# Two blocks of a transformer fused into one program, the layers of the second run inside the first

**Profiler page.** How to read it: one execution, slowest core, us unless ns; L and a number is a source line. 1 busy time by engine, 2 the same in 40 slices (tenths; PEclk the granted TensorE clock), 3 DMA queues, 4 the chain that set the end, 5 groups by cost and what they waited for, 6 DMA issues and landing times. The chain is left out here.

```text
span 2671.7 us, 43839 instructions
## 1 busy us (share of the span) xinstructions
PE 2369.4 (89%) x15787; PEld 2038.9 (76%) x15787; DVE 1763.0 (66%) x4599; ACT 1172.5 (44%) x2884; POOL 788.8 (30%) x1083
## 2 busy tenths in 40 slices
PE   3999999999999999999999656979797979797987
PEld 2888888888888888888888545767676767676765
DVE  5777777777777777777777555565656565656553
ACT  4555555555555555555555332323232323232321
POOL 1222222222222222222222122424242424242422
PEclk9999999999999999999999867999999999999999
DMA  5111112102111111121111220000000000000000
GB/s 181 48 48 72 48 48 72 46 35 79 49 72 47 46 67 48 48 72 49 72 48 48 93 77 15 1 17 1 17 1 17 1 17 1 17 1 16 1 9 8
DMA packets 47062, 110.40 MB, mean 41 GB/s; under 512 B 4864, under 2 KB 24192, under 8 KB 46720
## 3 DMA queue, kind: packets, MB, share of 16 engines
q1 hardware_dynamic: 46848, 107.60, 11.0%
HBM read 31.04 MB, written 8.39 MB: 15 GB/s over the span
## 5 line engine op out<-in xcount | busy, mean ns | idle before, releaser
L238 POOL TENSOR_SCALAR attention_probs<-attention_probs,attention_inverse 128x128 f32<-128x128 f32 (+3 forms) x516 | 273.1, 536 | 1059.6 <-DVE attention_inverse L505 1042.5
L420 ACT ACTIVATE attention_probs<-attention_probs,attention_lowest 128x128 f32<-128x128 f32 (+3 forms) x516 | 290.4, 564 | 320.4 <-DVE attention_lowest L499 320.3
L426 ACT ACTIVATE attention_probs_t_hi<-attention_turned 128x128 fp32r<-128x128 f32 (+3 forms) x514 | 220.5, 436 | 124.7 <-PE attention_turned L290 124.6
L511 DVE TENSOR_TENSOR attention_probs_t_lo<-attention_turned,attention_probs_t_hi 128x128 fp32r<-128x128 f32 (+3 forms) x514 | 237.9, 484 | 20.3 <-ACT attention_probs_t_hi L426 20.0
L1392 DVE SCALAR_TENSOR_TENSOR block_one_hidden<-block_one_hidden,block_one_gate_bank 128x512 f32<-128x512 f32 x136 | 93.2, 685 | 238.2 <-ACT block_one_hidden L1202 238.0
L1202 ACT ACTIVATE block_one_hidden<-block_one_gate_bank 128x512 f32<-128x512 f32 x136 | 81.2, 597 | 374.7 <-PE block_one_gate_bank L1065 374.5
L290 PE MATMUL attention_turned<-attention_ident,attention_probs 128*128 128x128 f32 x1283 | 224.5, 281 | 21.1 <-POOL attention_probs L238 5.9
L488 DVE TENSOR_SCALAR attention_probs<-attention_scores 128x128 f32<-128x128 f32 (+3 forms) x516 | 227.0, 481 | 0.8 <-PE attention_scores L280 0.6
L1080 PE MATMUL block_one_out<-block_one_down_hi,block_one_hidden_lo 128*128 128x256 f32 x544 | 164.1, 302 | 65.1 <-DVE block_one_hidden_lo L1402 64.4
L290 PEld LDWEIGHTS attention_turned<-attention_ident,attention_probs 128*128 128x128 f32 x1283 | 148.8, 140 | 90.9 <-POOL attention_probs L238 70.5
L263 PE MATMUL attention_proj<-attention_xt_hi,attention_w_stage_a 128*128 128x512 f32 x520 | 180.0, 407 | 42.3 <-POOL attention_distance L224 42.2
(11 more groups left out here) (216 smaller groups left out, 7088.9 us busy)
## 6 DMA issues: line engine op xcount, KB each, us to landing
attention_w_stage_a<-attention_w_qk SPq DMA_DIRECT2D x65, 512.0 KB, 2.9
attention_w_stage_b<-attention_w_qk SPq DMA_DIRECT2D x65, 512.0 KB, 2.9
attention_split_raw<-in_w_heads SPq DMA_DIRECT2D x16, 512.0 KB, 4.3
attention_xt_raw<-in_x_t SPq DMA_DIRECT2D x9, 512.0 KB, 5.0
attention_y_tokens<-in_x_tokens SPq DMA_DIRECT2D x8, 512.0 KB, 6.2
y_scratch<-attention_y_tokens SPq DMA_DIRECT2D x8, 512.0 KB, 3.2
block_one_x<-y_scratch SPq DMA_DIRECT2D x8, 512.0 KB, 3.8
out_result<-block_one_masked_scores SPq DMA_DIRECT2D x8, 512.0 KB, 2.9
```

Of the source, the lines that this page charges most:

```text
L238: pool.tensor_scalar(p, p, inverse[:, slot * T + t:slot * T + t + 1], 1.0, ALU.mult, ALU.mult).then_inc(probs_ready, 1)
L420: act.activation(p, p, ACT.Exp, bias=low[:, c:c + 1], scale=-1.0, accum_out=total[:, c:c + 1]).then_inc(exp_done, 1)
L426: act.activation(pt[HI][:, 0:t + 1, t * P:(t + 1) * P], turned[t % 2][:, 0:WIDTH[t]].rearrange("p (c n) -> p c n", c=t + 1), ACT.Copy).the ...
L511: dve.tensor_tensor(dst[LO], turned[t % 2][:, 0:WIDTH[t]].rearrange("p (c n) -> p c n", c=t + 1), dst[HI].bitcast(F32), ALU.subtract).then ...
```

**Timings so far.**

| | before |
|---|---|
| time, median of 3 runs (lowest to highest) | 2669.49 us (2667.82 to 2673.2) |
| time of the profiled execution | 2673.51 us |
| its span | 2671.7 us |
| PE busy | 2369.4 us (89%) |
| DVE busy | 1763.0 us (66%) |
| ACT busy | 1172.5 us (44%) |
| POOL busy | 788.8 us (30%) |
| mean granted clock of TensorE | 0.968 |

**Reference program.**

```python
scores = jnp.einsum('bqhd,bkhd->bhqk', q, k) / math.sqrt(DH)
scores = jnp.clip(scores, -1024.0, 1024.0)
scores = scores + _alibi_mask(H, s, s)[None]
attn = jax.nn.softmax(scores.astype(jnp.float32), axis=-1).astype(q.dtype)
...
out = jnp.einsum('bln,nk->blk', x, weight) * scale
...
out = out * jnp.minimum(max_norm / o_norm, 1.0)
...
inter = jnp.einsum('bhcd,bhde->bhce', qi * q_decay[None, :, :, None], kv)
scores = jnp.einsum('bhcd,bhsd->bhcs', qi, ki) * dmask[None]
intra = jnp.einsum('bhcs,bhse->bhce', scores, vi)
kv_new = r_C[None, :, None, None] * kv + jnp.einsum('bhcd,bhce->bhde', ki * k_decay[None, :, :, None], vi)
...
cur = jax.nn.silu(gate) * up @ down_proj[e].T
out = out + cur * combine[:, e:e + 1]
...
out = out + jax.nn.sigmoid(x @ shared_gate_w.T) * shared
```

**Change tried.** One program holds both blocks. The layers of block one for batch b-1 are cut into 58 steps and one of them is put after each of the slots 3 to 60 of the 112 slots of attention of batch b (14 slots for each pair of heads); attention's own work keeps its order. The layers of the last batch run beside the experts of batch 0, and the opening of the experts of batch b+1 beside the experts of batch b. The experts of all batches come after attention. The product down of a chunk is issued two chunks late instead of one.

Six PSUM banks are handed out in a ring, in the order in which TensorE asks for them, to the units of both blocks. The weights of attention are split head by head during the first batch (the low parts on POOL), stored to DRAM in split form, and read back for each pair of the later batches. The weights of the experts take over the memory of attention, and most of them are loaded and split during the experts of batch 0.

```diff
+def weave(main, slots, side, steps, lead=0, until=None):
+
+    until = until or slots
+    done = 0
+    for i in range(slots):
+        next(main)
+        while done < min(steps, steps * max(0, i + 1 - lead) // (until - lead)):
+            next(side)
+            done += 1
+    assert next(main, None) is None and next(side, None) is None
+
+
+def alone(part):
+    for _ in part:
+        pass
+
+
+SLOTS = 14
+LAYER_STEPS = 58
+SETUP_STEPS = 3
+OPENING_STEPS = 13
+PREPARE_STEPS = 2
+EXPERT_SLOTS = 3 * (CHUNKS - 1)
+
+
+def in_order(batches, begin, attention, setup, layers, prepare, opening, experts, close):
+    begin()
+    for b in range(batches):
+        if b == 0:
+            side, steps = setup(), SETUP_STEPS
+        else:
+            side, steps = layers(b - 1), LAYER_STEPS
+        if b == batches - 1:
+            side = chain(side, prepare(0), prepare(1), opening(0))
+            steps += 2 * PREPARE_STEPS + OPENING_STEPS
+        weave(attention(b), SLOTS * PAIRS, side, steps, lead=2, until=2 + max(steps, 4))
+    for b in range(batches):
+        side, steps = iter(()), 0
+        if b == 0:
+            side, steps = layers(batches - 1), LAYER_STEPS
+        if b < batches - 1:
+            side, steps = chain(side, opening(b + 1)), steps + OPENING_STEPS
+        weave(experts(b), EXPERT_SLOTS, side, steps, lead=0 if b == 0 else 12)
...
+    arena = m.sb("arena", [P, CHUNKS * 2 * CHUNK], F32R)
...
+    FIRST_CHUNKS, LAST_CHUNKS = 2, 2
+    carve = Carve(FIRST_CHUNKS * 2 * CHUNK)
+    xt = [carve.take(KC, S) for _ in range(2)]
...
+    w_qk = [carve.take(2, 2 * KC * DH) for _ in range(2)]
+    w_v = [carve.take(2, KC, 2 * DH) for _ in range(2)]
+    w_o = [carve.take(2, 2 * D) for _ in range(2)]
...
+    BANKS = 6
+    bank = [m.ps(f"bank_{i}", [P, S]) for i in range(BANKS)]
     out = [m.ps(f"out_{i}", [P, 2, D]) for i in range(2)]
...
+    w_qk_split = nc.dram_tensor("w_qk_split", (H0, P, 4 * KC * DH), F32, kind="Internal").ap()
+    w_v_split = nc.dram_tensor("w_v_split", (PAIRS, P, 4 * KC * DH), F32, kind="Internal").ap()
+    w_o_split = nc.dram_tensor("w_o_split", (PAIRS, P, 4 * D), F32, kind="Internal").ap()
...
+    use = {}
+
+    def take(pe, *name):
+        n = use[name] = len(use)
+        if n >= BANKS:
+            pe.wait_ge(bank_free[n % BANKS], n // BANKS)
+        return bank[n % BANKS]
...
+        def attention(b):
+            for n in range(PAIRS * b, PAIRS * (b + 1)):
+                A, B, C = 2 * n, 2 * n + 1, 2 * n + 2
+                more = C < heads
+                pe.wait_ge(qk_in[1], 16 * (n + 1))
+                projection(B, 0)
+                projection(B, 1)
+                yield
+                turn(A, 2)
+                pe.wait_ge(v_in[n % 2], 16 * (n // 2 + 1))
+                values(n, 0)
+                yield
+                turn(A, 3)
+                values(n, 1)
+                yield
+                wait_taken(pe, "q", B)
+                wait_taken(pe, "k", B)
+                score_tile(B, 0)
+                score_tile(B, 1)
...
+                yield
+                attended(A)
+                yield
+                score_tile(B, 2)
...
+        def projected(b, t):
+            row = t * P
+            for name, lo, hi in (("qk", 0, 2 * D), ("v1", 2 * D, 3 * D)):
+                target = take(pe, name, b, t)
+                for n, (p, c) in enumerate(SPLIT_PASSES):
+                    last = pe.matmul(target[:, 0:hi - lo], x2t[p[0]][:, c, row:row + P],
+                                     qkv[p[1]][:, c, lo:hi], start=(n == 0), stop=(n == 3 * KC - 1))
+                mark_ready(last, name, b, t)
...
+            projected(b, 0)
+            yield
+            yield
+            yield
+            yield
...
+                if t < T - 1:
+                    projected(b, t + 1)
+                yield
...
+                if c >= 2:
+                    contract(b, c - 2)
+                elif b > 0:
+                    contract(b - 1, CHUNKS - 2)
+                    contract(b - 1, CHUNKS - 1)
...
+        def weights_low(h):
+            n = h // 2
+            raw = w_raw[h % 2]
+            QK, V = 2 * KC * DH, KC * DH
+            pool.wait_ge(w_high, h + 1)
+            hi, lo = (w_qk[h % 2][:, x] for x in (HI, LO))
...
+        def load_qk(hd):
+            if hd < H0 + 2:
+                sp.wait_ge(qk_kept[hd % 2], 16 * (H0 // 2))
+            wait_ready(sp, "k", hd - 2)
+            sp.dma_start(whole(w_qk[hd % 2]), w_qk_split[hd % H0]).then_inc(qk_in[hd % 2], 16)
...
```

More of the change, by code:

```diff
@@ L56, in softmax_attention @@
[L56 to L66, removed]
@@ L69, in split_weights @@
[L69 to L112, removed]
@@ L763, in alone @@
-    def alone(part):
-        for _ in part:
-            pass
-    RAW = 512
-    raw = [h[:] for h in hidden] + [s[:] for s in share] + \
-        [x3[:, 2 * half:2 * half + 2].rearrange("p t d -> p (t d)") for half in range(2)]
-    def flat(ap):
-        names = "abcd"[:len(ap.shape) - 1]
-        return ap if len(names) == 1 else ap.rearrange(f"p {' '.join(names)} -> p ({' '.join(names)})")
-    pieces = []
-    for c in range(KC):
-        for lo, hi in ((0, 2 * D), (2 * D, 3 * D)):
-            pieces.append((weights["qkv"][:, c, lo:hi], *[x[:, c, lo:hi] for x in qkv]))
@@ L781, in block_one_layers @@
-    EARLY = len(pieces)
-    for c in range(CHUNKS):
-        pieces.append((flat(weights["gate_up"][c]), *[flat(x[:, c]) for x in gate_up]))
-        pieces.append((weights["down"][c], *[x[:, c] for x in down]))
-    def raw_piece(n):
-        return raw[n % len(raw)][:, 0:pieces[n][1].shape[1]]
-    def between(splitting, layers):
-        for _ in layers:
-            for _ in range(2):
-                next(splitting, None)
-    first_loads = [(power, tables["power"]), (ident, tables["ident"]), (ffn_w, weights["ffn_w"]),
-                   (ffn_scale, weights["ffn_scale"])]
@@ new lines, in mark_chunk, with wait_chunk @@
+    def mark_chunk(last, first, later, c):
+        last.then_inc(first if c == 0 else later, 1)
+    def wait_chunk(eng, first, later, b, c):
+        if c == 0:
+            eng.wait_ge(first, b + 1)
+        else:
+            eng.wait_ge(later, (CHUNKS - 1) * b + c)
+    first_loads = [(slope, slopes), (ident, tables["ident"]), (power, tables["power"])]
+    loads = [(ffn_w[:], weights["ffn_w"]), (ffn_scale, weights["ffn_scale"]), (wo[:], weights["wo"]),
+             (rms_w[:], weights["rms_w"])] + \
+            [(t[:], tables[x]) for x, t in dict(
@@ L922, in experts @@
-        def experts(b):
-            for c in range(1, CHUNKS):
-                yield
-                weight(b, c)
+                pe.wait_ge(rotated, T * b + t + 1)
+                for name, first in (("qt", 0), ("kt", H1)):
+                    target = take(pe, name, b, t)
+                    for g in range(BLOCKS):
+                        block_heads = turned[:, first + g * PER_BLOCK:first + (g + 1) * PER_BLOCK]
+                        last = pe.transpose(target[:, g * P:(g + 1) * P],
+                                            block_heads.rearrange("p a b -> p (a b)"), ident[:])
+                    mark_ready(last, name, b, t)
@@ new lines, in layers @@
+                yield
+                if t < T - 1:
+                    projected(b, t + 1)
+                yield
+                pe.wait_ge(attn_t_done, T * b + t + 1)
+                target = take(pe, "rows", b, t)
+                for g in range(BLOCKS):
+                    pe.matmul(target[:, 0:D], attn_t[:, g * P:(g + 1) * P], wo[:, g],
+                              start=(g == 0), stop=(g == BLOCKS - 1))
+                wait_taken(pe, "mixed", b, t)
+                for g in range(BLOCKS):
+                    last = pe.matmul(target[:, D:D + 1], attn_t_squares[:, g * P:(g + 1) * P], ones[:],
+                                     start=(g == 0), stop=(g == BLOCKS - 1))
@@ new lines, in layers, with prepare, expand @@
+                mark_ready(last, "rows", b, t)
+                yield
+                yield
+                yield
+            for _ in range(4):
+                yield
+        def prepare(c):
+            for _ in range(PREPARE_STEPS):
+                yield
+        def expand(b, c, which):
+            name = ("gate", "up")[which]
+            if b == 0 and which == 0:
+                pe.wait_ge(chunk_low, c + 1)
+            target = take(pe, name, b, c)
+            for n, (p, kc) in enumerate(SPLIT_PASSES):
+                last = pe.matmul(target[:], gate_up(c, p[0], which, kc), x3t[b % 2][p[1]][:, kc],
+                                 start=(n == 0), stop=(n == 3 * KC - 1))
+            mark_ready(last, name, b, c)
@@ new lines, in contract @@
+        def contract(b, c):
+            n = split_number(b, c)
+            pe.wait_ge(hidden_low, n + 1)
+            if c == 0 and b > 0:
+                pe.wait_ge(moe_done, b)
+            if c == 0 and b == 0:
+                pe.wait_ge(y_ready, batches)
```

(204 more changed lines are left out.)

1855 lines of the change are left out of this document (971 added, 884 removed).

**Predicted.** TensorE was taken to set the pace nearly everywhere. Filling its idle time saves about 225 us, leaving 2445 us; added waits of 42 and 5 us led to 2490 us, between 2400 and 2580.

**After the run.** Change in run time: +1.3%.

The changed kernel took 2704.2 us (median of 4 runs, 2699.21 to 2707.47) beside 2668.65 us for the kernel before in the same comparison: a ratio of 1.0131, with an interval of 1.0117 to 1.0145. It is slower by 1.3%. Its profiled execution took 2704.05 us and has a span of 2701.9 us, with TensorE busy for 2377.0 us (before 2369.4); so TensorE idles for 324.9 us, and before for 302.3 us. The work is the same and the idle time was not removed; it was moved.

A forecast was written before the change was run, and what follows sets the result against it.

The forecast's parts named there:

- What goes away: Start, stretch between the blocks and block one: TensorE idle time that the change fills, together about 225 us, leaving 2445 us.
- 20 us at the start: First 40 us, without matmuls: attention now waits for one head's weights instead of sixteen, put at 20 us.
- 77 us in the hole between the blocks: Three slices between the blocks lack about 1.15 slices, 77 us; batch 0's layers and the weight split leave the path.
- 130 us of idle time inside block one: Block one's steady part: 19 us of every 140 idle, over about 950 us some 130 us, which goes.
- other matmuls cover the layers' waits: Layers moved into attention: their waits for rotations, masks and norms are covered there by other matmuls.
- I allow 6 us a batch: Attention with layers: DVE bursts delay the softmax, 6 us a batch in seven batches, 42 us.
- bursts of VectorE that delay the softmax: Attention with layers: DVE's work fits, but its bursts delay the softmax; covered by 6 us a batch.
- VectorE's work against TensorE's: First half of a batch, 97 us of attention: about 112 us of DVE work against 131 us of TensorE; it fits.
- The layers' own work on TensorE: Layers of block one: estimated at 36 us of TensorE a batch, beside 40 us of DVE.
- Batch 0 and the experts of batch 0: Experts of batch 0 share POOL with the weight split, allowed 5 us; no cost was listed for attention of batch 0.
- The strongest way to be slower: 58 steps of seven batches: 406 places where TensorE can wait, at 0.7 us each 284 us instead of 42, about 2730 us.

**Why the prediction was wrong.**

Forecast were 2490 us, faster; measured were 2704.2 us, slower by 1.3%.

The main cause: TensorE meets the layers' steps inside attention before the other engines' in-order queues have reached what it needs, and idles. Attention of batches 1 to 6, which ran at 181 us a batch, took 1503.4 us, 250.6 a batch, with 187.4 us of TensorE idle in it. With nothing changed but TensorE's share of the inserted steps, put one slot later than that of the other engines, the kernel took 2615.52 us, 88.7 us less, and was 2.0% faster than the kernel before (interval 0.978 to 0.9813). So the place of the steps alone decides on which side of the kernel before the time ends. It is not the whole of the idle time: batches 1 to 6 then took 1436.3 us, and TensorE still idled for 131.4 us in them.

The Trainium skill, in "TensorE: Matmul & The Clock Gate", section "Architectural detail: the array is 16× 32×32, not 1× 128×128", calls the queues of ScalarE and VectorE strictly first in, first out. This trace agrees: the second half of a rotation, whose inputs were there at 552.02 us, ran at 554.36, behind a softmax step of attention that stood ahead of it and had waits of its own.

Point by point:

- *What goes away*: 20 us at the start, 77 us in the hole between the blocks, 130 us of idle time inside block one. This was right in part. The start gave 39.7 us. The hole, 70.5 us idle of 141 before, went from its place, but attention of batch 7 with the first opening and the experts of batch 0 with the last layers now idle for 57.6 and 44.9 us. The experts without layers are busy for 508.50 of 520.10 us, and a chunk takes 4.18 us instead of 5.08. The step "other matmuls cover the layers' waits", by which the 130 us of idle in block one were to go, is the one that was only half true: taking the layers out of a batch of block one freed 58.6 us (132.9 - 520.10 / 7), and attention paid 69.6 us (250.6 - 181) for taking them in.
- *"I allow 6 us a batch" for the waits in attention.* This is the step that failed. Attention of batches 1 to 6 idles for 31.2 us a batch (187.4 / 6), where attention before idled for 4.5 (35.7 us in 8 batches): 26.7 us more, four to five times the allowance. The prediction did say that a step which is not ready holds attention, but worked out no price of its own for it: what it weighed were bursts of VectorE that delay the softmax. In batch 2 TensorE waited 2.2 us for the probabilities and 25.4 us for data of the layers themselves. The prediction weighed VectorE's work against TensorE's (112 us against 131) and concluded that it fits. It does fit: VectorE was busy for 99.85 of the 157.1 us. But a busy share tells nothing of when, in a queue that works in order, the one operation comes that TensorE needs. The amount of work ahead in the queue counts too: with nearly three fifths of the layers' elementwise time left out, 13.6 of those 31 us went and 17.5 stayed. As a sum: with 4.5 + 6 us a batch the six batches would have idled for 63 us, and they idled for 187.4; batch 7 and the experts of batch 0, at 15.5 us by the same allowances, idled for 102.5. These 124 and 87 us are about the 214 us between 2490 and 2704.2.
- *The layers' own work on TensorE*, put at 36 us a batch, measured 42.8 (1316.04 / 6 = 219.3 busy, against 1412.34 / 8 = 176.5 before). Part of it is the clock, which stood at 0.95 in this stretch and at 1.00 in attention before.
- *Batch 0 and the experts of batch 0* were given 0 and 5 us as costs. Attention of batch 0 took 15.3 us more, which the prediction had not counted: a pair took 23.9 us while weights were split and stored beside it, against 22.3. The experts of batch 0 with the layers of batch 7 took 167 us, 44.9 of them idle, at a clock of 0.83. There the layers wait for each other with only some 71 us of experts (17 chunks of 4.18 us) to cover them; the longest single wait, 11.9 us, is for a layer norm. No run changed this stretch, so that reason is read from the waits alone.
- *The strongest way to be slower*, 0.7 us at each of 406 places, was the right direction with the wrong picture, and its 2730 us lie near the measured time partly by luck: there were not 58 small waits in a batch but a few long ones. In attention of batch 2 the layers' products kept TensorE waiting ten times, for 25.4 us together and up to 5.4 us at once.

Was the bunching of the steps to blame? Not by itself. With the same steps over nearly the whole batch, 102 of its 112 slots, the kernel took 2711.47 us. In batch 2 the waits for the layers' own data shrank from 25.4 to 5.1 us, and others took their place: 8.5 us for the probabilities, and 15.0 us that look like waits for banks of the ring, held longer by copies that now stood 1.8 slots behind. With the steps spread so and TensorE's share one slot later the time was 2652.04 us. Two steps to a slot took 2882.09 us, so denser is worse. With five banks instead of six the changed kernel, one step to a slot, took 2732.86 us, 29 us more; the ring is not what held it.

What stays open: of the 21.8 us of idle that are left in batch 2 with one step to a slot and TensorE's share a slot later, 10.1 us look like waits for a bank, 7.2 are for the probabilities and values of attention, and 3.2 for the layers' own data; no run took any of them away, and none joined the later place with less work on the other engines. That a wait is for a bank of the ring is inferred from whom the product waited for, where it reads nothing of that engine's result. With the steps spread, three such waits vanish when TensorE's share comes later, which agrees with it, but no run changed the ring there.

**What to carry to other kernels.**

When two chains of work are merged into one order on engines that work in order, an average of busy time per engine says whether the work fits, not whether it is there in time: count for each dependence how many operations of the other chain stand ahead of the producer in its queue, and give the consumer that much more of its own work first. Then shift one engine's share of the guest chain against the others by a place before anything is rebuilt; here that one number was worth 88.7 us of 2704.2, while spreading the steps evenly was worth nothing. And idle time that is moved is not idle time that is removed: compare the busy engine's idle total before and after, here 302.3 and 324.9 us.

**What the runs showed of the hardware.**

The short waits cost clock as well as time. Before, attention ran at a granted clock of 1.00; in the pairs with layers it was 0.93, a mean of stretches at 2.4 GHz and stretches at 1.2 GHz. The same product, a projection of twelve matmuls, on TensorE in the changed kernel, first after unbroken work and at a granted clock of 1.00, then shortly after a wait of 1.87 us and at a mean of 0.70:

```profile
497.03 2.91 PE L396 MATMUL fused_bank<-fused_arena 128*128 128x512 f32 x12
...
538.94 4.17 PE L396 MATMUL fused_bank<-fused_arena 128*128 128x512 f32 x12
```

It took 1.26 us longer. This is in the busy time, not in the idle time, so a table of waits leaves it out: with two steps to a slot the idle time of a batch rose by 17 us and the busy time by 7 us (225.21 against 217.97), though the work was the same.
